# Other tokens loaded ahead of the heads, their queries made sooner, and the token path and the last expert job reordered

## The diff under test

The load of the other tokens is issued ahead of the first head and second tail. VectorE takes their norms before window 0 and not in it. Their transposes, projection and saving move one to three steps earlier. GpSimd's constant fill of the values is split, the large part put ahead of the load of the small parameters. In the token path the sum with the bias (`token_raw`, which frees the shared bank) and the second norm (`token_second`) are put ahead of the clip of their step; the transposes of a tile move one step later. In the last window the logits come behind job 3. At the end the last tile's logits are put ahead of expert job 7, and `h` of job 5 is transposed ahead of those of 3 and 4.

```diff
-TURN_BANKS = (6, 4, 5, 6, 4, 5, 2, 0)
+TURN_BANKS = (6, 4, 5, 4, 5, 6, 2, 0)
+TURN_ORDER = (0, 1, 2, 5, 3, 4, 6, 7)
+HIDDEN_ORDER = {0: 1, 1: 1, 2: 1, 5: 2, 6: 3, 3: 4, 4: 4, 7: 5}
@@ SyncE, loads
+            sp.dma_start(x_sb[:, 1:NT], x_in[:, 1:NT]).then_inc(x_rest_in, 16)
+            load_tail(1)
             load_head(0)
-            load_tail(1)
-            sp.dma_start(x_sb[:, 1:NT], x_in[:, 1:NT]).then_inc(x_rest_in, 16)
             load_head(1)
@@ GpSimd
+            def set_ones():
+                step(nc.gpsimd.memset(v_sb[:, :, :, :, HD:], DEN))
+            def set_counts(s):
+                nc.gpsimd.tensor_copy(v_sb[:, :, CH - 1, :, HD:], count....to_broadcast([128, 2, NH, VW - HD])).then_inc(s.v_ones, 1)
...
+            set_ones()
             step(nc.gpsimd.memset(ctx_tail[:, :, :, TAIL:], 0.0))
...
             inverse_roots(s, 0, 1, 1)
+            inverse_roots(s, 1, NT, 2)
             pool.wait_ge(early_done, 16)
-            set_ones(s)
-            inverse_roots(s, 1, NT, 2)
+            set_counts(s)
@@ ScalarE, side
                     if c == 0:
+                        if not general and w == 0:
+                            turned(2, slice(TT, TOK), 0)
                     if c == 1:
                         if tile is not None and odd:
                             tokens_turned(tile)
+                        if not general and w == 0:
+                            turned(3, slice(TT, TOK), 1)
...
+                        if tile is not None and odd:
+                            exp_logits(tile)
+                        if not general and w == 0:
+                            sum_head(1, 0)
@@ ScalarE, end
                 tokens_turned(NT - 1)
-                hidden_turned(3)
-                hidden_turned(4)
+                hidden_turned(5)
                 exp_logits(NT - 1)
...
-                for j in (5, 6, 7):
+                for j in (3, 4, 6, 7):
                     hidden_turned(j)
@@ VectorE
                     dve.wait_ge(x_rest_in, 16)
                     moments([x_sb[:, i] for i in range(1, NT)], 1)
+                    step(normalised([xn[:, i] for i in range(1, NT)], [x_sb[:, i] for i in range(1, NT)], 1, 2))
+                    clean_normalised(1, NT)
@@ VectorE, side
-                    if not general and w == 1 and c < 2:
-                        queries_saved(slice(c, c + 1), slice(TT, TOK), ..., 2 + c)
+                    if not general and w == 0 and c == 2:
+                        queries_saved(slice(0, 1), slice(TT, TOK), ..., 2)
+                    if not general and w == 1 and c == 0:
+                        queries_saved(slice(1, 2), slice(TT, TOK), ..., 3)
@@ VectorE, loop over chunks
+                        if tile is not None and odd and c == 0:
+                            token_second(tile)
+                        if tile is not None and not odd and c == 1:
+                            token_raw(tile)
                         if n + 1 < CH * windows:
                             clip(n + 1)
@@ VectorE, end
                 hidden_early(slice(0, FIRST))
+                token_raw(last)
                 token_delta(last)
                 token_moments(last)
-                dve.wait_ge(s.silu_ready, 3)
-                hidden_early(slice(FIRST, EARLY))
                 token_first(last)
                 hidden_late(5)
                 token_second(last)
                 hidden_late(6)
+                dve.wait_ge(s.silu_ready, 3)
+                hidden_early(slice(FIRST, EARLY))
@@ TensorE, side
                     if c == 0:
-                        if not general and w == 1:
-                            query_rest(1)
...
-                        if tile is not None and odd:
-                            turn_tokens(tile)
+                        if not general and w == 0:
+                            turn_rest(0)
                     if c == 1:
+                        if not general and w == 0:
+                            turn_rest(1)
+                        if tile is not None and odd:
+                            turn_tokens(tile)
...
+                        if not general and w == 0:
+                            query_rest(0)
...
                     if c == 2:
-                        if not general and w == 0:
-                            turn_rest(1)
                         if w + 1 < windows:
                             project_values(w + 1, 0)
                         if not general and w == 0:
-                            query_rest(0)
+                            query_rest(1)
@@ TensorE, end
                 turn_tokens(last)
-                pe.wait_ge(s.hT_saved, FIRST)
+                pe.wait_ge(s.hT_saved, 1)
+                turn_hidden(5)
+                pe.wait_ge(s.xnT_ready, NT)
+                logits(last)
+                gate_up(7, 0)
+                gate_up(7, 1)
+                pe.wait_ge(s.hT_saved, 3)
                 turn_hidden(3)
                 turn_hidden(4)
-                pe.wait_ge(s.h_ready, 3)
-                gate_up(7, 0)
-                pe.wait_ge(s.xnT_ready, NT)
-                logits(last)
-                gate_up(7, 1)
-                turn_hidden(5)
                 turn_hidden(6)
```

More of the change, by code:

```diff
@@ L294, in inverse_roots @@
                 nc.gpsimd.tensor_tensor(rstd[:, i0:i1], var_eps[:, i0:i1], neg_half[:, i0:i1], ALU.pow).then_inc(s.rstd_ready, 1)
[L296 to L300, removed]
+            def set_ones():
+                step(nc.gpsimd.memset(v_sb[:, :, :, :, HD:], DEN))
+            def set_counts(s):
+                nc.gpsimd.tensor_copy(v_sb[:, :, CH - 1, :, HD:], count.unsqueeze(2).unsqueeze(3).to_broadcast([128, 2, NH, VW - HD])
+                                      ).then_inc(s.v_ones, 1)
             s = main
@@ L433, in silu_late @@
                     act.wait_ge(s.gu_psum, 2 * j + 2)
-                    after(act, s.h_ready, j - EARLY + 1 if j - EARLY > 1 else 0)
+                    after(act, s.h_ready, HIDDEN_ORDER[j - 2] if j - EARLY > 1 else 0)
                     nc.scalar.activation(silu_g[:, j % 2], PS[:, JOB_BANKS[j][0], 0:JW], ACT.Silu).then_inc(s.silu_ready, 1)
                 def hidden_turned(j):
-                    act.wait_ge(s.hT_psum, j + 1)
+                    act.wait_ge(s.hT_psum, TURN_ORDER.index(j) + 1)
                     nc.scalar.copy(hT[:, j], PS[:, TURN_BANKS[j], 0:SUB * 128].rearrange("p (s t) -> p s t", s=SUB)).then_inc(s.hT_saved, 1)
@@ L458, in side @@
                             sum_head(0, 1)
+                        if not general and w == 0:
+                            turned(2, slice(TT, TOK), 0)
+                    if c == 1:
                         if tile is not None and odd:
                             tokens_turned(tile)
-                    if c == 1:
+                        if not general and w == 0:
+                            turned(3, slice(TT, TOK), 1)
                         if w == 0:
@@ L465, in side @@
                             keys_saved(w + 1, 1)
-                            if not general and w > 0:
-                                sum_head(w + 1, 1)
+                        if tile is not None and odd:
+                            exp_logits(tile)
                         if not general and w == 0:
-                            turned(2, slice(TT, TOK), 0)
+                            sum_head(1, 0)
+                        if not general and 0 < w < windows - 1:
+                            sum_head(w + 1, 1)
                         if not general and w == 1:
@@ L472, in side @@
                             queries_spread(slice(2, 3))
-                        if tile is not None and odd:
-                            exp_logits(tile)
                     if c == 2:
-                        if not general and w == 0:
-                            turned(3, slice(TT, TOK), 1)
                         if w + 1 < windows:
@@ L480, in side @@
                         if not general and w == 0:
-                            sum_head(1, 0)
                             sum_head(1, 1)
@@ L623, in attention_output, with token_raw, token_delta @@
                                             rden[:].rearrange("p (g s) -> p g s", g=NG4), ALU.mult).then_inc(s.ctx_ready, 1)
-                def token_delta(t):
+                def token_raw(t):
                     dve.wait_ge(s.od_psum, t + 1)
                     nc.vector.tensor_tensor(raw[:], PS[0:TT, M_BANK, 0:H], bo_bc, ALU.add).then_inc(s.od_saved, 1)
+                def token_delta(t):
                     dve.wait_ge(s.od_saved, t + 1)
@@ L715, in side @@
                     first = t == 0
-                    if not general and w == 0 and c == 0:
-                        step(normalised([xn[:, i] for i in range(1, NT)], [x_sb[:, i] for i in range(1, NT)], 1, 2))
-                        clean_normalised(1, NT)
                     if not general and w == 0 and c == 1:
@@ L721, in side @@
```

(37 more changed lines are left out.)

## The program it belongs to

```python
# x (8, 56, 256), ctx (8, 1500, 256), mask (8, 1500); 16 heads of 16; all fp32
q = ln(x) @ Wq.T + bq ; k = ctx @ Wk.T + bk ; v = ctx @ Wv.T + bv
s = clip(q k^T / 4, -50, 50), masked keys at -50 ; p = softmax(s)
delta = clean((p v) @ Wo.T + bo) * clip(residual_scale, 0, 0.3)
x = x + ln(delta) * gamma + beta
t = ln(x)
scores = sigmoid(t @ gate_w)            # 64 experts; best 4 of 8 groups, then best 6 experts, on scores + bias
y = sum over the 6 experts of w * (silu(t @ w_gate) * (t @ w_up)) @ w_down   # each expert takes its first 48 tokens
out = x + y + (silu(t @ ws_gate) * (t @ ws_up)) @ ws_down
```

## Baseline

| | before |
|---|---|
| time, median of 3 runs | 174.57 us (174.42 to 175.91) |
| profiled execution: its own time | 174.38 us |
| profiled execution: span of the slowest core | 172.6 us |
| spans of the 8 cores | 167.4 to 172.6 us |
| mean granted clock of the 8 cores | 0.947 to 0.979 |
| TensorE busy | 140.7 us (82%) |
| VectorE, ScalarE, GpSimd busy | 85.2, 83.5, 10.3 us |

### Its profile

The page is one execution under the profiler, slowest core; times in us unless marked ns, Lnnn a source line. Parts: engine busy times, 40 slices in busy tenths (PEclk is TensorE's granted clock), DMA queues, the critical chain, the costliest instruction groups (busy, mean ns, idle before and its releaser), DMA issues.

```text
span 172.6 us, 4063 instructions; the slowest of 8 cores (167.4 to 172.6 us)
## 1 busy us (share of the span) xinstructions
PE 140.7 (82%) x1676; PEld 91.3 (53%) x1676; DVE 85.2 (49%) x280; ACT 83.5 (48%) x139; POOL 10.3 (6%) x22
## 2 busy tenths in 40 slices
PE   0297789693999996869899699989799986939990
PEld 0175457453776664656567466746354443527760
DVE  2560671726523593465475117385355793468001
ACT  3015857835255875734748636464444626640000
POOL 2400300000000030000020000011000011000000
PEclk9999999998589999987999999999999997896999
DMA  5899999999904979976879100009999995000000
GB/s 47 252 306 270 375 324 361 253 303 335 307 34 103 263 240 265 300 253 153 330 154 407 78 4 2 0 9 293 327 297 341 326 387 221 0 0 4 0 4 23
DMA packets 7293, 34.30 MB, mean 199 GB/s; under 512 B 846, under 2 KB 3062, under 8 KB 5606
## 3 DMA queue, kind: packets, MB, share of 16 engines
q1 hardware_dynamic: 6838, 33.66, 61.6%
q10 hardware_dynamic: 432, 0.33, 0.9%
HBM read 33.93 MB, written 0.06 MB: 197 GB/s over the span
## 4 chain that ended last, share of the span: by engine, by line
PE 64%; DVE 14%; ACT 9%; issue 7%; DMA 1%; POOL 1%; POOLq 0%; DVEq 0%; ACTq 0%
PE PS L846 12%; PE PS L916 10%; PE PS L835 10%; PE PS L862 8%; PE PS L1089 6%; PE PS L879 6%; ACT p_sb L392 4%; PE PS L888 3%; DVE p_sb L613 2%; ACT room_h L367 2%; PE PS L998 2%; DMA x_sb<-in_x 1%; POOL rstd L294 1%; PE PS L937 1%; PE PS L1076 1%
## 5 line engine op out<-in xcount | busy, mean ns | idle before, releaser
L392 ACT ACTIVATE p_sb<-PS,sc_bias,sc_scale 125x896 f32<-125x896 f32 (+1 forms) x24 | 26.3, 1097 | 22.3 <-PE PS L862 22.2
L613 DVE TENSOR_SCALAR p_sb<-p_sb 125x896 f32<-125x896 f32 (+1 forms) x24 | 14.9, 625 | 40.2 <-ACT p_sb L392 40.2
L846 PE MATMUL PS<-wv_raw,ctx_tail 128*125 128x256 f32 (+1 forms) x96 | 27.0, 421 | 0.8 <-ACT room_h L367 0.7
L835 PE MATMUL PS<-ctx_tail,wk_raw 128*128 128x376 f32 x64 | 25.5, 526 | 0.5 <-ACT room_v L382 0.5
L916 PE MATMUL PS<-w_slots,ownT 128*64 128x384 f32 x112 | 22.0, 523 | 2.3 <-ACT neg L418 1.5
L846 PEld LDWEIGHTS PS<-wv_raw,ctx_tail 128*125 128x125 f32 (+1 forms) x96 | 18.0, 200 | 4.9 <-issue 1.3
L862 PE MATMUL PS<-q_bd,room_k 32*125 32x112 f32 (+1 forms) x384 | 17.4, 297 | 3.3 <-issue 1.9
L367 ACT ACTIVATE room_h<-room_h 128x1124 f32<-128x1124 f32 x16 | 18.2, 1137 | 0.0
L879 PEld LDWEIGHTS PS<-p_sb,room_v 125*32 125x32 f32 (+1 forms) x768 | 11.0, 109 | 12.7 <-issue 12.1
L879 PE MATMUL PS<-p_sb,room_v 125*32 125x56 f32 (+1 forms) x768 | 14.7, 216 | 3.0 <-issue 3.0
L835 PEld LDWEIGHTS PS<-ctx_tail,wk_raw 128*128 128x128 f32 x64 | 12.4, 205 | 7.2 <-issue 1.2
(11 more groups left out here) (134 smaller groups left out, 138.2 us busy)
## 6 DMA issues: line engine op xcount, KB each, us to landing
w_slots<-in_wgu SPq DMA_DIRECT2D x7, 1536.0 KB, 11.3
room_h<-in_ctx SPq DMA_DIRECT2D x8, 1124.0 KB, 8.1
w_slots<-in_wd SPq DMA_DIRECT2D x4, 1536.0 KB, 13.8
ctx_tail<-in_ctx SPq DMA_DIRECT2D x8, 376.0 KB, 7.9
room_h<-in_wgu SPq DMA_DIRECT2D x1, 1536.0 KB, 8.1
pack<-in_pack SPq DMA_DIRECT2D x1, 1424.5 KB, 18.6
x_sb<-in_x SPq DMA_DIRECT2D x1, 336.0 KB, 13.0
wqT<-in_wq ACTq DMA_DIRECT2D x1, 256.0 KB, 6.1
```

The lines of the kernel that those rows point to most:

```text
L392: nc.scalar.activation(p_sb[0:r, n % 2].rearrange("p (g x) -> p g x", g=NG4), PS[0:r, S_BANK:S_BANK + GR, 0:KH * PAIR], ACT.Exp, bias=sc_b ...
L613: nc.vector.tensor_scalar(p, p, EXP_MIN, EXP_MAX, ALU.max, ALU.min).then_inc(s.p_ready, 1)
L835: ins = mm(PS[:, K_BANK[j], 0:TAIL], wk_raw[:, k, js], ctx_tail[:, w % TAILS, k, 0:TAIL], start=(k == 0), stop=(k == KH - 1))
L846: ins = mm(PS[0:rows[c], K_BANK[half], c % 2 * H:(c % 2 + 1) * H], ctx_tail[:, w % TAILS, k, keys], wv_raw[:, k], start=(k == 0), stop=(k ...
```

## On the chip

New time over old: 0.9222, so faster.

| | before | after |
|---|---|---|
| time, median | 175.05 us (174.42 to 175.91, 4 runs) | 161.49 us (161.12 to 161.81, 4 runs) |
| ratio to before | | 0.9222, 95% interval 0.9170 to 0.9274 |
| profiled execution: its own time | 174.38 us | 161.81 us |
| its slowest core's span | 172.6 us (core 0) | 160.0 us (core 2) |
| spans of the 8 cores | 167.4 to 172.6 us | 154.8 to 160.0 us |

The account below looks back on a forecast made before the run. TensorE, 82% busy with 64% of the chain, was taken as the bound through its waits and clock. Gains of 5 + 0.5 + 2.5 + 0.8 + 1.8 = 10.6 us, less about 2 us, gave 166.0 us, between 162.5 and 170.5.

Parts of the forecast that it names:

- The token path, 3.3 us foreseen: Windows: TensorE's waits for the second norm, 2.5 us, and for the shared bank, 0.8 us, both go.
- The queries, 5 us: Window 2: queries saved two steps earlier remove a TensorE wait and the clock's fall behind it, together about 5 us.
- an earlier clip: First clip: comes about 0.5 us sooner, as the norms no longer stand behind a late load.
- the step that the wait goes: Ahead of window 2's scores: TensorE's wait until ScalarE has spread the queries disappears, 1.9 us.
- The end, 1.8 us: After the last tile: logits put first bring the routing forward by up to 2.8 us, taken as 1.8 us.
- The deduction of 2 us: Whole run: about 2 us taken off the gain, for the slowest of eight cores and clock falls elsewhere.
- The sum without the deduction, 10.6 us: Whole run: gains of 5, 0.5, 2.5, 0.8 and 1.8 us added, 10.6 us.
- The way to a slower run: Window 0: TensorE waits longer on norms and transposes, clock falls early, 43 us fall stays: 177 us; slower chance 0.03.

Follow-up runs that it names:

- the queries' part alone: Kernel before with only the other tokens' earlier load, norms, transposes, projection and saving, and the split constant fill: 170.79 us, ratio 0.9775.

## Afterwards

### Why the prediction was too small

Faster was right, and so was what bounds the kernel: TensorE's waits and its clock. The time came out at 161.49 us, below the range of 162.5 to 170.5 us. The main cause of the gain is the order of the token path in the windows: the sum with the bias and the second norm ahead of the clip, the transposes one step later, and the exponential of the logits ahead of the sum of the next head. With it alone the kernel took 167.0 us (ratio 0.9585, 7.3 us less, interval 6.1 to 8.4 us); with the queries' part alone 170.79 us (0.9775, 3.9 us less), and with the end's part alone 171.86 us (0.9786, 3.7 us less). By stretches the two slowest cores, before and after, differ by 1.2 us up to the first tile's projection, 8.8 us between the tiles and 2.6 us behind the last.

**The token path, 3.3 us foreseen, was the term that was mis-sized: it is 5.8 us on a core, and 7.3 us in the time.** The term held the waits for the second norm (2.5 us) and one wait of 0.8 us for the bias sum to free the shared bank. The list of TensorE's waits in the kernel before had two more that the change shortens, and both were left out: a second bank wait of 0.8 us, ahead of the shared expert (L908), and one of 1.5 us ahead of the expert job of window 5 (L916), for an exponential that stood on ScalarE behind the sum of the next head:

```profile
PE PS L916 <- ACT neg L418: 1.5, 1, 1.5
...
PE PS L908 <- DVE raw L627: 0.8, 1, 0.8
...
```

In the changed kernel with only the exponential put back behind that sum, its stretch grew by 1.1 us on all eight cores; with only the bias sum and the norm put back behind the clip, the two bank waits of 0.8 us returned, the waits for the norm did not, and the three stretches grew by 2.4 us. So the later transposes are what hides the norm. With all of them the stretches between the tiles' projections went from 23.26, 28.44 and 26.53 us to 21.33, 26.16 and 24.98 us, 5.8 us. The waits of the list account for 5.3 us of it (0.3 us of the 1.5 us stays); the other 0.5 us was not traced.

What the time lost beyond 5.8 us goes with two things that only some cores had. One is a stop inside a group of value matmuls of window 3. It stood in the chain as 1.76 us of "issue" at 72.9 us, with the clock down from 75 to 80 us behind it, and it was not priced. It made this stretch 26.3 to 27.0 us on three cores, the slowest of all among them, and the stretch took 22.7 to 24.2 us on the others. With the token order it was gone: 21.3 us on every core of the changed kernel. Without the token order it stayed, whether the queries were moved (up to 2.04 us) or the end (up to 1.76 us). The other is a fall of the clock in window 0 on two cores before, which made them start the first tile about 3 us later than the rest (56.2 and 56.5 us) and reach 172.2 us without such a stop. It was absent with the token order alone, though nothing of that order acts in window 0, so a share of the 7.3 us may be how these cores happened to run; how large it is stays open.

**The queries, 5 us and 0.5 us for an earlier clip: 4.0 us on core 1, but the step that the wait goes failed.** The wait of 1.9 us ahead of window 2's scores was rightly read as waiting for the queries: before, ScalarE stood idle for 1.05 us until they were clean, and spread them at once. But it is 1.85 us after the change as well, on all eight cores. The start of the spreading on core 1, before and after:

```profile
42.65 0.67 ACT L443 ACTIVATE q_bd<-qT,early 128x112 f32<-128x112 f32 x2 [1.05 <-DVE qT L574]
```

```profile
40.36 0.65 ACT L448 ACTIVATE q_bd<-qT,early 128x112 f32<-128x112 f32 x2
```

After the change the queries are ready 2.6 us ahead of their spreading, although each step of their making moved by one step of the loop and not by the two that the forecast had; the spreading now stands on ScalarE behind the saving of the keys and a head's sum of 1.13 us. TensorE also comes there earlier against ScalarE, as a wait of 0.9 us for the shared bank just ahead of it went, and so it waits as long as before. With the spreading put ahead of both, the wait was 0.24 us and the kernel took 159.42 us.

What came instead, on core 1: the scores of window 2 start 2.3 us sooner (43.41 to 41.11 us), from TensorE's first work starting 1.0 us sooner (7.20 to 6.20 us), from a wait of 0.7 us for a head's sum that went, and from the bank waits, 1.0 and 0.9 us in window 1 before and one of 0.5 us in window 0 after; the other 1.7 us comes behind these scores, where the clock no longer fell. The first clip, forecast 0.5 us sooner, is 0.3 us sooner on core 1 (18.16 to 17.88 us) and 0.7 us in the mean of the cores. Between 36 and 52 us the clock had been 0.79 to 0.89 on all eight cores, and was 1.00 on five of them after the change, on all eight with the queries' part alone, each in one profiled execution. The forecast had tied the fall of the clock to this one wait. The wait stayed and the fall went in most cores, so it does not hang on this wait alone; that the other idle pieces around it count is likely, but no run moved them by themselves. TensorE's busy time in that stretch of core 1 went from 13.18 to 14.15 us of 16. On the slowest core after, one of the three whose clock still fell, the first tile starts only 1.2 us sooner than on the slowest before.

The Trainium skill ("TensorE: Matmul & The Clock Gate", Part 1: The HAM clock gate) has the clock set by how busy TensorE has been of late, with two levels, and calls the moment of the change variable from run to run. The traces fit this: with the same order of instructions and the same wait of 1.85 us, five cores kept 1.00 and three fell to 0.89. These three also had their first keys later than the others, so variation by itself is not shown.

**The end, 1.8 us: 1.6 us up to the down projection on a core at full clock, 1.75 us on the slowest, and 0.9 us behind it.** The mechanism was right up to the down projection; the 0.9 us behind it had no term. The logits start 0.15 us behind the tokens instead of 2.91 us; job 7, now behind them, holds back the last third of the routing on cores whose clock fell (its 16 matmuls take 4.32 us on the slowest core, 2.80 us at full clock), and the down projection starts 20.4 us after the last tile's projection there, and 18.8 us at full clock.

**The deduction of 2 us, for a clock that falls elsewhere, was wrong in sign.** In the windows the clock fell less, not elsewhere: from 66 to 82 us it had been 0.89 on four cores and was 1.00 on all eight. The sum without the deduction, 10.6 us, with the two waits left out (2.3 us) would have been 12.9 us, and the spans fell by 12.6 us. That closeness is luck in good part: on the slowest cores the queries gave 1.2 us and not 5.5 us, and the stretches between the tiles gave 8.8 us with the stop, which neither sum has.

The way to a slower run, that TensorE waits longer in window 0 for the other tokens' transposes, showed in part: a wait of 1.42 us for ScalarE's copy of the first transposes is new on every core. In nearly the same place seven of the eight cores had waited 1.2 to 1.4 us before for a head's sum, and that wait went, so the new one costs next to nothing there.

### What to carry to other kernels

Price a reordering by the whole list of waits of the engine that bounds the kernel, line by line, and ask of each line whether the new order touches its releaser, also on an engine where the change looks like tidying. A wait marked "issue" has a cause all the same: look at what the releasing engine does just ahead of it, because data that is ready earlier gives nothing while its last handler still stands behind another job. And with eight cores compare the same stretch on all of them, since a stop that only some cores have sets the time of the whole.

### What the runs showed of the hardware

The stop inside the value matmuls goes with a packet of the instruction queue. On core 0 before, between 72.00 and 72.25 us (queue, kind: packets, MB, share of 16 engines):

```profile
q8 instruction: 1, 0.02, 23.7%
```

On core 1, between 70.50 and 70.75 us:

```profile
q8 instruction: 1, 0.02, 22.8%
```

The matmuls go on at 74.66 us on core 0, 2.4 to 2.7 us behind that packet, and at 72.80 us on core 1, 2.0 to 2.3 us behind it; on core 5 the packet is at 71.25 us and they go on at 74.37 us. TensorE reached this place 0.7 to 0.9 us behind the packet on core 0 and 1.7 to 1.9 us behind it on core 1, so an instruction block that comes late fits the lengths. On core 3 the packet is between 70.0 and 70.5 us, TensorE reaches the same matmul over 3 us later and does not stop, which fits too. No run moved the block alone, and the rows do not say which engine's instructions the packet holds, so this stays a reading. The Trainium skill ("Runtime: NRT & Kernel Launch", Instruction fetch mechanics) says that each engine streams its instructions in blocks over a DMA queue of its own and that the cost is mostly hidden; if the reading holds, here it was not, by up to 2.59 us; on core 0 the DMA engines were 96% busy in the microsecond of the packet, with the load of a head under way.

The same program showed spans that differ by 5.2 us between its cores. In the changed kernel 1.6 us of that is the clock during expert job 7 (18.76 us on cores 1 and 7 against 20.4 us on the six others from the last projection to the down projection), and about 3 to 4 us stand on cores 2, 5 and 6 ahead of the first projection (51.5 to 52.2 us against 47.9 to 48.9 us), where the first tail landed later (their first keys' matmuls took 5.3 us, the others' 4.0 to 4.8 us) and the clock fell at window 2.
